# Summing a selective scan in column groups, loading its input in one transfer, spreading its step size from float32 rows, and normalising in quarters

**Profile.** How to read it: one execution, slowest core, us unless ns; L and a number is a source line. 1 busy time by engine, 2 the same in 40 slices (tenths; PEclk the granted TensorE clock), 3 DMA queues, 4 the chain that set the end, 5 groups by cost and what they waited for, 6 DMA issues and landing times. The chain is left out here.

```text
span 860.1 us, 11524 instructions
## 1 busy us (share of the span) xinstructions
PE 691.2 (80%) x4451; PEld 535.6 (62%) x4451; DVE 515.8 (60%) x594; ACT 334.4 (39%) x474; POOL 428.3 (50%) x308
## 2 busy tenths in 40 slices
PE   1849900699888998999993789999997887569997
PEld 1525600366555665666762679999984665349996
DVE  5065731988888998999816776553213565375542
ACT  1430331455444544455305433454402334346340
POOL 0030417687888888899717444455505011045541
PEclk9989955599999999999996789999996999869997
DMA  4040178999999999999407004230002000041200
GB/s 114 1 84 3 22 63 159 195 211 216 220 215 213 213 226 223 221 226 230 97 6 216 8 1 129 66 92 0 1 1 28 1 1 3 0 116 50 80 14 21
DMA packets 60466, 85.74 MB, mean 100 GB/s; under 512 B 35448, under 2 KB 49316, under 8 KB 60420
## 3 DMA queue, kind: packets, MB, share of 16 engines
q1 hardware_dynamic: 59344, 84.43, 45.7%
q10 hardware_dynamic: 1076, 0.68, 0.3%
HBM read 82.36 MB, written 2.73 MB: 99 GB/s over the span
## 5 line engine op out<-in xcount | busy, mean ns | idle before, releaser
L732 DVE TENSOR_TENSOR_SCAN hs<-PS,xs 128x888 f32<-128x888 f32 x128 | 248.6, 1992 | 60.8 <-ACT PS L687 32.4
L711 POOL TENSOR_TENSOR xs<-xs,bb 128x888 f32<-128x888 f32 x128 | 243.0, 1921 | 61.2 <-DMA xs<-x_rows 60.2
L621 PE MATMUL PS<-hs,c_diag 128*74 128x192 f32 x1184 | 224.7, 338 | 0.0
L621 PEld LDWEIGHTS PS<-hs,c_diag 128*74 128x74 f32 x1184 | 165.8, 148 | 42.5 <-issue 24.1
L687 ACT ACTIVATE PS<-PS,a_neg 128x864 f32<-128x864 f32 x128 | 123.5, 966 | 149.8 <-PE PS L611 148.5
L1201 POOL TENSOR_TENSOR moe_hid_lo<-moe_hid,moe_hid_hi 128x592 fp32r<-128x592 f32 x72 | 109.3, 1542 | 114.8 <-ACT moe_hid_hi L1373 114.6
L611 PE MATMUL PS<-rows_bc,sel 12*128 12x512 bf16 (+1 forms) x256 | 52.0, 378 | 65.3 <-DMA rows_bc<-bc_rows 36.8
L1246 PE MATMUL PS<-moe_x_hi,moe_w_hi 128*128 128x296 f32 x288 | 89.9, 322 | 16.1 <-issue 14.3
L1263 PE MATMUL PS<-moe_w_hi,moe_hid_hi 128*128 128x192 f32 (+1 forms) x360 | 97.5, 271 | 0.9 <-DVE moe_gT L1488 0.9
L1263 PE MATMUL PS<-moe_w_lo,moe_hid_hi 128*128 128x192 f32 (+1 forms) x360 | 97.4, 271 | 0.0
L1379 ACT ACTIVATE moe_hid<-PS,VB 128x592 f32<-128x592 f32 x72 | 54.3, 756 | 110.4 <-PE PS L1246 101.7
(11 more groups left out here) (234 smaller groups left out, 823.1 us busy)
## 6 DMA issues: line engine op xcount, KB each, us to landing
xs<-x_rows SPq DMA_DIRECT2D x128, 444.0 KB, 9.7
moe_w<-in_L_ffn_w SPq DMA_DIRECT2D x8, 576.0 KB, 5.4
moe_w<-in_L_ffn_w SPq DMA_DIRECT2D x8, 384.0 KB, 3.4
moe_w<-in_L_ffn_w SPq DMA_DIRECT2D x16, 192.0 KB, 4.0
rows_bc<-bc_rows SPq DMA_DIRECT2D x32, 83.2 KB
moe_w<-in_L_ffn_W SPq DMA_DIRECT2D x8, 288.0 KB, 3.1
img<-in_x SPq DMA_DIRECT2D x3, 576.0 KB, 7.2
moe_w<-in_L_ffn_W SPq DMA_DIRECT2D x8, 192.0 KB, 2.5
```

The costliest lines, as they stand in the source:

```text
L621: mm = pe.matmul(bank(6 + b % 2)[0:2 * T, 0:DI // 2], c_diag[:, b % 2, 2 * T * t:2 * T * (t + 1)], hs[:, b % 2, :, t, :], start=(t == 0), ...
L711: pool.tensor_tensor(x, x, bb[:, b % 2, :].unsqueeze(1).to_broadcast([128, GRP, T]), ALU.mult).then_inc(s_u, 1)
L732: dve.tensor_tensor_scan(hs[:, b % 2, :, :, c].rearrange("p f t -> p (f t)"), decay_ps(n), xs[:, c, :], 0.0, ALU.mult, ALU.add).then_inc(s ...
```

**Old kernel.**

| what | value |
|---|---|
| median of three runs | 866.6 us |
| profiled execution, its own time | 861.81 us |
| its span | 860.1 us |
| PE / DVE / POOL / ACT busy | 691.2 / 515.8 / 428.3 / 334.4 us |
| granted TensorE clock, mean | 0.906 |
| DMA moved | 85.74 MB in 60,466 packets, 35,448 of them under 512 B |
| scan loop: first scan starts, block ends | 146.96 us, about 449.5 us |

**Reference program.**

```python
xz = x @ W_in;  xp, z = split(xz, 2)                 # x: 16 x 37 x 192, xp and z: 384 wide
Bm, Cm = split(xp @ W_x, 2)                          # 64 states each
dt = softplus(xp @ W_dt + b_dt)
A = -exp(A_log)
def step(h, inp):                                    # over the 37 tokens
    x_t, dt_t, B_t, C_t = inp
    h = exp(dt_t[..., None] * A) * h + (dt_t * x_t)[..., None] * B_t[:, None, :]
    return h, einsum('bdn,bn->bd', h, C_t)
y = (scan(step) + xp * D) * silu(z)
return y @ W_out

def _layernorm(x):                                   # six of them in the tower
    m, v = mean(x, -1), var(x, -1)
    return (x - m) / sqrt(v + eps)
```

**Modification.** The sums over states are done by tokens in four groups of ten: a group's matmul has 32 weight columns, C standing in two of them, and writes its own 32 PSUM partitions. Four consecutive matmuls address the four groups. They are issued in four portions of 3, 3, 2 and 2 rounds after steps 1 to 4 of the next image. At the end the first half of the output projection is issued before the last image's sums. The load of x for two steps is one DMA over 128 partitions, its source a view of 2 x 64 (repeated) x 1776 elements. dt is stored by the preparing block as float32 rows, 4 per image; the loop loads those and spreads them by float32 matmuls with 4 rows, without the bf16 parts, their computation and their store per image. The norms work on two pieces of four stretches of 74 tokens: the variance goes to four groups of 32 partitions, square root and reciprocal run on 128 x 74, and a matmul with a one-row selector spreads the result back to 96 partitions.

```diff
-            var matmul: pe.matmul(var_ps[p][0:P, 0:b - a], over, sq[:, k, a:b], ...)
+            for j in range(4):
+                mm = pe.matmul(s["bank"](2 + p)[32 * j:32 * (j + 1), 0:q], over[:, 0:32], piece(sq, width, p)[:, k, j],
+                               start=(k == 0), stop=(k == K - 1))
...
+    for p in range(2):
+        pe.wait_ge(s["rstd"], s["base"] + p + 1)
+        for j in range(4):
+            r = slice(32 * j, 32 * (j + 1))
+            mm = pe.matmul(rstd_spread(s, width, p)[:, j, :], s["first_row"][r, :], s["rstd_q"][r, p, 0:q],
+                           start=True, stop=True)
...
-        dve.reciprocal(std[:, a:b], std[:, a:b]).then_inc(s["rstd"], 1)
+        dve.reciprocal(s["rstd_q"][:, p, 0:q], s["rstd_q"][:, p, 0:q]).then_inc(s["rstd"], 1)
...
-    bc_d = nc.dram_tensor("bc_rows", [B, ROWS, P, T], BF16).ap()
+    dt_d = nc.dram_tensor("dt_rows", [B, KI, P, T], F32).ap()
...
+                        sp.wait_ge(s_z0, m + 1)
+                        sp.dma_start(dt_d[:, m, :, :].rearrange("b p t -> p b t"),
+                                     dt[:, m, :].rearrange("p (b t) -> p b t", t=T)).then_inc(s_dst, 16)
                     sp.wait_ge(s_xst, 16 * KI)
+                    sp.wait_ge(s_dst, 16 * KI)
...
-                    for u in range(2):
-                        src = x_d[b, 2 * u:2 * u + 2].rearrange("m p t -> (m p t)")[at:at + 2 * COLS]
-                        sp.dma_start(xs[u * NS:(u + 1) * NS, 2 * j:2 * j + 2, :].rearrange("p s f -> p (s f)"),
-                                     src.partition_broadcast(NS)).then_inc(s_x[j], 16)
+                    src = x_d[b].rearrange("(u m) p t -> u (m p t)", u=2)[:, at:at + 2 * COLS]
+                    sp.dma_start(xs[:, 2 * j:2 * j + 2, :].rearrange("p s f -> p (s f)"),
+                                 src.unsqueeze(1).to_broadcast([2, NS, 2 * COLS])).then_inc(s_x[j], 16)
...
-                        r = slice(32 * g, 32 * g + ROWS)
+                        r = slice(32 * g, 32 * g + KI)
                         mm = pe.matmul(decay_ps(n)[:, x0:x1], sel[r, c // (STEPS // 2), :],
                                        rows[r, b % 2, at + x0:at + x1], start=True, stop=True)
...
-                    for t in range(first, last):
-                        mm = pe.matmul(bank(6 + b % 2)[0:2 * T, 0:DI // 2],
-                                       c_diag[:, b % 2, 2 * T * t:2 * T * (t + 1)], hs[:, b % 2, :, t, :],
-                                       start=(t == 0), stop=(t == T - 1))
+                    for i in range(first, last):
+                        for q in range(CG):
+                            t = q * CT + i
+                            if t < T:
+                                at = q * TILES + 32 * i
+                                mm = pe.matmul(bank(6 + b % 2)[32 * q:32 * q + 32, 0:DI // 2],
+                                               c_diag[:, b % 2, at:at + 32], hs[:, b % 2, :, t, :],
+                                               start=(i == 0), stop=(i == CT - 1 or t == T - 1))
...
+                pe.wait_ge(s_sc, ALL - 2)
+                project_out(0, B // 2, 2 * ((ALL - 3) % 3))
+                sums(B - 1, 0, CT)
                 turn_y(B - 1)
-                project_out(1, B)
+                project_out(1, B, 2 * ((ALL - 2) % 3))
```

More of the change, by code:

```diff
@@ L57, in layer_norm_sems, with piece @@
 def layer_norm_sems(sem):
-    return {n: sem(f"norm_{n}") for n in ("mean", "centred", "squared", "var", "std", "rstd", "out")}
+    return {n: sem(f"norm_{n}") for n in ("mean", "centred", "squared", "var", "std", "rstd", "spread", "out")}
 LN2, LN_SCAN, LN_MOE0, LN_ATT, LN_OUT, LN_MOE1 = (2 * n for n in range(6))
-def layer_norm_pe(pe, s, x, sq, over, mean_ps, var_ps, pieces):
-    for p, (a, b) in enumerate(pieces):
+def piece(x, width, p):
+    return x[:, :, 0:width].rearrange("p k (j q i) -> p k j q i", j=4, q=2)[:, :, :, p, :]
@@ L68, in layer_norm_pe, with rstd_spread @@
+def rstd_spread(s, width, p):
+    q = width // 8
+    return s["PS"][:, 4 * (1 - p) * BANK:4 * (2 - p) * BANK].rearrange("p (j f) -> p j f", j=4)[0:P, :, 0:q]
+def layer_norm_pe(pe, s, x, sq, over, width):
+    n, q = width // 2, width // 8
+    for p in range(2):
         for k in range(K):
-            mm = pe.matmul(mean_ps[p][0:P, 0:b - a], over, x[:, k, a:b], start=(k == 0), stop=(k == K - 1))
+            mm = pe.matmul(s["bank"](p)[0:P, 0:n], over, piece(x, width, p)[:, k], start=(k == 0), stop=(k == K - 1))
@@ L70, in layer_norm_pe @@
         mm.then_inc(s["mean"], 1)
-    for p, (a, b) in enumerate(pieces):
+    for p in range(2):
         pe.wait_ge(s["squared"], s["base"] + p + 1)
         for k in range(K):
-            mm = pe.matmul(var_ps[p][0:P, 0:b - a], over, sq[:, k, a:b], start=(k == 0), stop=(k == K - 1))
+            for j in range(4):
+                mm = pe.matmul(s["bank"](2 + p)[32 * j:32 * (j + 1), 0:q], over[:, 0:32], piece(sq, width, p)[:, k, j],
+                               start=(k == 0), stop=(k == K - 1))
@@ L75, in layer_norm_pe, with layer_norm_act @@
         mm.then_inc(s["var"], 1)
-def layer_norm_act(act, s, xc, sq, std, eps, var_ps, pieces):
+    for p in range(2):
+        pe.wait_ge(s["rstd"], s["base"] + p + 1)
[3 more added lines that the diff above has]
+                           start=True, stop=True)
+        mm.then_inc(s["spread"], 1)
+def layer_norm_act(act, s, xc, sq, eps, width):
     act.activation(s["first"][:, :], eps[:, :], ACT.Sqrt)
-    for p, (a, b) in enumerate(pieces):
+    for p in range(2):
@@ L81, in layer_norm_act @@
         act.wait_ge(s["centred"], s["base"] + p + 1)
-        act.activation(sq[:, :, a:b], xc[:, :, a:b], ACT.Square).then_inc(s["squared"], 1)
-    for p, (a, b) in enumerate(pieces):
+        act.activation(piece(sq, width, p), piece(xc, width, p), ACT.Square).then_inc(s["squared"], 1)
+    for p in range(2):
         act.wait_ge(s["var"], s["base"] + p + 1)
-        act.activation(std[:, a:b], var_ps[p][0:P, 0:b - a], ACT.Sqrt, bias=eps).then_inc(s["std"], 1)
-def layer_norm_dve(dve, s, x, xc, std, out, mean_ps, pieces):
-    for p, (a, b) in enumerate(pieces):
+        act.activation(s["rstd_q"][:, p, 0:width // 8], s["bank"](2 + p)[:, 0:width // 8], ACT.Sqrt,
+                       bias=eps[:, :]).then_inc(s["std"], 1)
@@ L90, in layer_norm_dve @@
+def layer_norm_dve(dve, s, x, xc, out, width):
+    n, q = width // 2, width // 8
+    for p in range(2):
         dve.wait_ge(s["mean"], s["base"] + p + 1)
-        dve.tensor_tensor(xc[:, :, a:b], x[:, :, a:b],
-                          mean_ps[p][0:P, 0:b - a].unsqueeze(1).to_broadcast([P, K, b - a]),
+        mean = s["bank"](p)[0:P, 0:n].rearrange("p (j i) -> p j i", j=4)
+        dve.tensor_tensor(piece(xc, width, p), piece(x, width, p), mean.unsqueeze(1).to_broadcast([P, K, 4, q]),
                           ALU.subtract).then_inc(s["centred"], 1)
-    for p, (a, b) in enumerate(pieces):
+    for p in range(2):
@@ L95, in layer_norm_dve @@
         dve.wait_ge(s["std"], s["base"] + p + 1)
-        dve.reciprocal(std[:, a:b], std[:, a:b]).then_inc(s["rstd"], 1)
-        dve.wait_ge(s["rstd"], s["base"] + p + 1)
-        dve.tensor_tensor(out[:, :, a:b], xc[:, :, a:b],
-                          std[:, a:b].unsqueeze(1).to_broadcast([P, K, b - a]),
+        dve.reciprocal(s["rstd_q"][:, p, 0:q], s["rstd_q"][:, p, 0:q]).then_inc(s["rstd"], 1)
+    for p in range(2):
+        dve.wait_ge(s["spread"], s["base"] + p + 1)
+        dve.tensor_tensor(piece(out, width, p), piece(xc, width, p),
+                          rstd_spread(s, width, p).unsqueeze(1).to_broadcast([P, K, 4, q]),
@@ L130, in build_tower @@
         sq = sb("sq", [P, K, TOK])
-        std = sb("std", [P, TOK])
-        norm = dict(layer_norm_sems(sem), first=sb("first_sqrt", [P, 1]))
+        first_row = sb("first_row", [128, P])
+        norm = dict(layer_norm_sems(sem), first=sb("first_sqrt", [128, 1]), rstd_q=sb("rstd_q", [128, 2, TOK // 8]),
+                    first_row=first_row, PS=PS, bank=bank)
         build_tokens(nc, A, sem, sb_in, bank, locals())
@@ L143, in build_tokens @@
     h, ident, over, ones, eps, V, VB = (g[n] for n in ("h", "ident", "over", "ones", "eps", "V", "VB"))
-    xc, sq, std = (g[n] for n in ("xc", "sq", "std"))
+    first_row = g["first_row"]
+    xc, sq = (g[n] for n in ("xc", "sq"))
     NP = B * N
@@ L197, in _ @@
                 pool.memset(eps[:, :], EPS).then_inc(s_const, 1)
-                pool.wait_ge(s_const, 4)
+                pool.memset(first_row[:, :], 0.0).then_inc(s_const, 1)
+                pool.wait_ge(s_const, 5)
+                for j in range(4):
+                    pool.memset(first_row[32 * j:32 * j + 1, :], 1.0).then_inc(s_const, 1)
+                pool.wait_ge(s_const, 9)
                 pool.affine_select(out=ident[:, :], in_=ident[:, :], compare_op=ALU.not_equal, fill=1.0,
@@ L280, in _ @@
                 pe.wait_ge(s_y0, 4)
```

(134 more changed lines are left out.)

43 lines of the change are left out of this document (19 added, 24 removed).

**Forecast.** DMA and TensorE were nearly full in the image loop; without the per-image store the scan would be longer than DMA. Savings of 12 (loop), 7 (start), 10 (tail) and 6 (norms) sum to 35 us, to 832; predicted 834, range 803 to 875.

**Outcome.** Slower: a run takes 95.4% more time than it did.

The changed kernel takes 1690.45 us (1685.82 to 1696.62, four runs) beside 865.89 us before: 1.954 times as long, 95% interval 1.947 to 1.960. The profiled execution has a span of 1684.1 us, 824.0 more than before. Outside the loop over images little moved: from the start of the block behind it to the end it is 409.3 us (1274.8 to 1684.1) beside 410.5.

What follows compares the result with a forecast made beforehand.

Steps and rivals of the forecast that it cites:

- the new x load: In the image loop: 3.64 MB of x an image at 238 GB/s takes 15.3 us, leaving the scan as the longer.
- the float32 spread: In the image loop: the pair of matmuls goes from 0.39 us to about 0.9 plus 0.15; TensorE needs about 15 us an image.
- a portion of three rounds of sums: In the image loop: takes 1.2 to 1.6 us instead of 1.85 if the four column groups overlap.
- The feared rival: Sums in the loop: column groups do not overlap, sums stay 12.2 us, image about 24, kernel about 950; slower given 0.16.
- The small terms: Savings around the image loop: 7 us net before it, 10 in the tail, 6 in the norms.
- The first scan: Start of the loop: dt rows come ahead of x loads, dt stores lengthen the preparing block; net 7 us less.
- The tail: After the last scan: last image's sums shrink from 12.2 us to 4, a projection moves ahead; 10 us less.
- A norm's reciprocal: In the norms: six norms, an estimated 1 us less each, 6 us in all.
- For the loop: Over 16 images: 17.1 us an image instead of 18.5, about 20 us less, of which 12 counted.

**Why the prediction was wrong.**

The prediction was 834 us, range 803 to 875; the time was 1690.

**The step that failed: the new x load was priced at the old rate.** The prediction took 3.64 MB of x an image at 238 GB/s, 15.3 us, and gave the merged load, one transfer over 128 partitions in place of two over 64, no term of its own. It never asked how a transfer is shared out among the 16 engines. The main cause of the measured outcome is this load: its source is led by a dimension of 2 (two halves, each repeated 64 times), and by the share and the packets two engines carry it. The DMA share in the loop is 0.13 and the rate 54 GB/s, two packets are in flight 94% of the time, a load of 909 kB takes some 17 us, and an image, four loads, takes 69.6 us. Before, each of the two sources was led by its 64 repeats, and the share was 1.02 at 216 GB/s. Putting the two loads of 64 partitions back, with all the rest of the change kept, brought the kernel from 1690 to 929.5 us; the merged load alone, put into the kernel before, took it from 861.6 to 1710.7 us. And when the source was led by 4, with the same bytes over the same 128 partitions, the share was 0.26, the rate 106 GB/s, four packets were in flight 92% of the time, and the time was 1157 us. The profile does not name the engines; that they are two and four is read from the shares and the packets. The Trainium skill states the rule, on the page DMA: Bandwidth & Descriptors, section Rules for kernel authors: an outermost dimension smaller than 16 confines the whole transfer to at most that many engines. The traces agree, at 2 and at 4.

The same section of the Trainium skill advises one transfer of 128 partitions in place of two over halves. By the runs that is not so when the halves come from a source that two rows lead: two transfers 929.5 us, one 1690 us.

**The second step that failed: the float32 spread.** The spread is the pair of matmuls that copies dt to the states; the change makes it from float32 rows instead of bf16 parts. The prediction gave the pair 1.05 us and TensorE about 15 us an image. The 1.05 was right at the high clock: with the float32 rows alone in the kernel before, clock 1.00, the sums follow 1.05 us behind the spread. But that kernel took 929.6 us, since beside the sums with 74 columns TensorE needs 21.8 us an image. With sums in column groups, which shorten that work, the granted clock in the loop was 0.50, the spread took 2.07 us, and TensorE was again full, 40.00 of 40 us, at 22.8 us an image: 929.5 us. The prediction reckoned the spread and the sums of the changed loop at the clock of the kernel before (0.96 to 1.00); at 0.50 a portion of three rounds of sums took 2.15 us too, where 1.2 to 1.6 were reckoned. With the x load and the bf16 spread both put back, the clock was still 0.54, but the spread took 0.60 us, TensorE was busy 27 to 30 of 40 us, and the kernel took 840.6 us. No run had column groups and the float32 spread at the high clock, so whether 15 us an image would then have held is not shown.

By the profiled spans, one execution each, put back in this order: 1684.1 after the change, 926.5 with the x load undone (758 less), 843.1 with the float32 spread undone too (83 less), 17 less than the 860.1 before. So 758 + 83 - 17 = 824.

**The feared rival did not come.** The prediction saw a slower kernel, about 950 us, if the four column groups of the sums did not overlap. They do: the 37 sums of the last image took 3.45 us with 32 columns in four groups against 12.19 with 74, both at a clock of 1.00 and in kernels that spread from bf16 parts, and the prediction had 4. The Trainium skill's page TensorEngine Tiling (Array Packing), section Overview, gives up to 4 times for dimensions of 32 or less. The trace agrees, at 3.5 times.

**The small terms.** All came out smaller than predicted, and one of them not for the reason given. The first scan began 5 us earlier once the x load was put back (141.8 beside 147.0), where 7 were predicted because the rows of dt would come ahead of the x loads. But it began as early with the bf16 parts put back too (141.4), and with the float32 rows alone hardly earlier (146.3), their stores holding the preparing block until 134.5 instead of 120.4; so the rows did not bring it. The tail, from the last scan's end to the start of the next block, was predicted 10 us shorter and came 7 shorter: 16.1 us in the 840.6 us kernel (415.4 to 431.5) beside 23.3 (426.3 to 449.6). A norm's reciprocal fell from 1.99 to 0.62 us, with a spread added behind it; the 410.5 us behind the loop, with four norms, became 409.3 in the changed kernel (4 predicted).

For the loop the prediction brought an image from 18.5 us to 17.1 and counted 12 us of that, since the loop's ends already ran faster. The 18.5 was the pace of one stretch in the middle: over the whole loop an image took 17.5 us before (279.3 us from the first scan to the last, for 16). In the 840.6 us kernel, which spreads from bf16 parts, it took 17.1 (274.0 us), and that is 5 us less in all.

**What to carry to other kernels.**

Before a transfer is priced at the rate of its neighbours, read its two access patterns as the engines will share them: here what led the source decided how many of the 16 worked (what the destination does to it was not tried), and a DMA share that stands at 2/16 or 4/16 for a whole stage tells it at a glance. Price matmuls of a new shape at either level of the clock, not only at the one that the old shapes were granted, and see that the stage bears the lower one. A change of several parts should be read part by part: here, put back in turn, one part had lost 758 us and one 83, and the rest had gained 17.

**What the runs showed of the hardware.**

At a share of 2/16 the loop moved 54 GB/s, 27 for each of two engines, and at 4/16 106, about 26.5 each, while all 16 in the kernel before moved 216 GB/s at a share of 1.02, 13.5 each. A packet of 7,104 bytes took 0.27 us with two or four in flight and 0.51 us with 16 (medians). So what limits 16 engines there is not the pace at which one can go; what it is, no run shows.

A TensorE without a gap can stay at the low clock: with sums in column groups and a float32 spread it was busy 40.00 of 40 us in every 40 us window from 185 to 465 us, at 0.50 (1.2 GHz) in all of them. With 28 zero rows added to the spread the loop was at 0.50 as well, and with the bf16 spread at 0.54 to 0.63 from 145 to 385 us, there with gaps. With 74 columns and two x loads it was at 0.96 to 1.00 from 205 us to the end of the scans, in the kernel before and with the float32 rows of dt alone. The runs do not show why.
